# Two layers of normalise-and-convolve on one Trainium2 core: the second load of a pair moved ahead of the store of the odd chunk

## The chip, the cores and the metric

The kernel runs on one core of a Trainium2 chip. The metric is device time in microseconds (us), the median of the runs shown. The engines are named as the profile names them: PE is TensorE, PEld its weight loads, DVE is VectorE, ACT is ScalarE, POOL is GpSimd, SP is SyncE, which here issues every transfer.

## The reference

The input x has 16 images of 16 channels and 512 x 512 pixels, f32. Two layers of the same shape follow each other. Cut to what matters:

```
# layer 0: group norm, a 3x3 convolution whose kernel each image mixes for itself
pooled  = x.mean(axis=(2, 3))
routing = softmax(pooled @ fc_w.T + fc_b)          # per image, 3 experts
kernels = einsum('bn,noihw->boihw', routing, w_experts)
x = x + conv3x3(gn(x), kernels)                    # reflect padding, + bias
# layer 1: group norm, quantise with ONE maximum over all images, 3x3 convolution in integers
scale_input = max(abs(gn(x))) / 128
x = x + (conv3x3(round(clip(gn(x) / scale_input))) * (scale_input * scale_weight) + bias)
```

Layer 0 needs the statistics of a whole image before its first convolution, since the group norm and the mixing of the experts are folded into the weights. Layer 1 needs the maximum over all images, so layer 0 must be over first.

## The kernel before, in words

The program has two stages. The first does layer 0 for all 16 images and writes its result y to a DRAM tensor `mid`. The second reads `mid` back chunk by chunk, does layer 1 and writes `out`. The change lies in the first stage.

An image is cut into KC = 16 chunks of 32 rows, each a tile of 128 x 2056 f32 (1028 KB). The input of a whole image, and of four chunks of the next one, lies in `xs`. A chunk's convolution is 48 matmuls for an even chunk (`evens`, L458) and 96 for an odd one (`odds`, L476, two rounds of 48). The profile shows two matmul records for each, so 96 and 192. An odd chunk's matmuls read rows of its pair's even chunk too, so the slots of a pair of chunks come free together, when the odd one is convolved.

The engines in the first stage, image b being convolved, k its chunk, and the input of image b+1 arriving:

- PE convolves chunk k into one of two halves of PSUM (`acc`). Before chunk n it waits until ACT has moved chunk n-2 out.
- ACT moves a chunk out of PSUM into `y` (L388, which signals `y_done`) and then squares it (L393). `y` has two buffers, one for even and one for odd chunks. Ahead of L388, ACT waits on `mid_out[k % 2]` until the store of the chunk two before, out of the same buffer, has landed.
- DVE does in turn the maximum of a square (`greatest`, L689) and the statistics of an arriving chunk of the next image (`statistics`, L615, four instructions, which wait for the load to land). It does them in a fixed order written in the code: `greatest(k)`, then `statistics` of arriving chunk i = k+4. After k = 11 stand first the summary of the chunks so far (`early_means`, L625 and L626), then the statistics of i = 15, the last arriving chunk, then `late_means` (L632 to L638).
- PE has two small jobs for the next image inside the last chunks of this one. In the middle of chunk k = 14 it sums the statistics over partitions (L484, L485), for which it waits for DVE's L638, and for ACT's move of chunk 13. In the middle of chunk k = 15 it does L491, for which it waits for the mixed weights, the end of a chain on DVE, POOL and ACT that begins with the result of L485.
- SP issues the loads of x (`load_x`, L214), the stores of an even chunk (`store(b, d, 0)`, L238, two DMAs) and of an odd one (`store(b, d, 1)`, L245 and L249, six DMAs). Ahead of a store it waits for `y_done` of that chunk (L233).

SP's order for pair d of an image (chunks 2d and 2d+1) before the change: store of the even chunk; wait until both chunks of the pair are convolved (L258); load into the even chunk's slot; store of the odd chunk, behind its wait for ACT; load into the odd chunk's slot. All transfers of SP go through one queue. In an image, the load into the slot of chunk c is arriving chunk i = c+4 of the next image for c < 12. So pair d = 5 (c = 10 and 11) loads i = 14 and i = 15, the last two. Pairs 6 and 7 load the first four chunks of the image after next. In the last image the same places load chunks of `mid` (L269) for the second stage, into `xs` again.

Of the kernel before, what the change touches and what calls it, by code (L numbers as in the profile page):

```python
# [38 lines left out]
def conv_preact_pair(nc, x, ends, w_experts, fc, columns, w_int8, consts, out):  # L39
# [11 lines left out]
    with ExitStack() as ctx:  # L51
# [151 lines left out]
        with nc.Block() as block:  # L203

            @block.sync
            def _(sp):
# [3 lines left out]
                def load_x(b, i, odd):  # L210
                    sp.wait_ge(x_in[i % RING], 16 * (b * (KC // RING) + (i // RING + 1)))
                    sp.sem_inc(load_turn, 1)
                    c = chunk_of(i)
                    sp.dma_start(xs[:, slot_of(c, odd), :], x[b, c]).then_inc(x_in[i % RING], 16)  # L214

                def load_ends(b, odd):
                    sp.dma_start(ends_x[:, odd, :, :], ends[b]).then_inc(ends_in[odd], 16)
# [13 lines left out]
                def store(b, d, e):  # L231

                    sp.wait_ge(y_done, b * KC + (2 * d + e + 1 + AHEAD))  # L233
                    to = mid_pairs[b * (KC // 2) + d]
                    if e == 0:
                        for a in range(2):
                            rows = slice(2 * a * T, 2 * (a + 1) * T)
                            sp.dma_start(to[:, rows, a * HALF:(a + 1) * HALF].rearrange("h r w -> r h w"),  # L238
                                         y[rows, 0, :].rearrange("r (h w) -> r h w", h=2)).then_inc(mid_out[0], 16)
                    else:  # L240
                        for q in range(G):
                            a = 1 - q // 2
                            rows = slice(q * T, (q + 1) * T)
                            if q % 2 == 0:
                                sp.dma_start(to[:, rows, a * HALF:(a + 1) * HALF].rearrange("h r w -> r h w"),  # L245
                                             y[rows, 1, :].rearrange("r (h w) -> r h w", h=2)).then_inc(mid_out[1], 16)
                            else:
                                for h in range(2):
                                    sp.dma_start(to[h, rows, a * HALF:(a + 1) * HALF],  # L249
                                                 y[rows, 1, (1 - h) * HALF:(2 - h) * HALF]).then_inc(mid_out[1], 16)  # L250

                def image(b, odd, left):
                    for d in range(KC // 2):
                        store(b, d, 0)

                        for c in (2 * d, 2 * d + 1):
                            if c % 2 == 0:
                                sp.wait_ge(conv_done, 12 * KC * b + 24 * (d + 1))  # L258
                            if left > 1 or (left == 1 and c < KC - LEAD):
                                if c < KC - LEAD:  # L260
                                    load_x(b + 1, c + LEAD, 1 - odd)
                                else:
                                    load_x(b + 2, c - (KC - LEAD), odd)
                                    if c == KC - 1:
                                        load_ends(b + 2, odd)
                            elif left == 0:
                                if c < 2:
                                    sp.wait_ge(mid_out[c], SENT[c] * (KC // 2 + 1))
                                sp.dma_start(xs[:, c, 0:CW], mid_chunks[c]).then_inc(first_in, 16)  # L269
                            if c % 2 == 0:  # L270
                                store(b, d, 1)

                with sp.Fori(0, B // 2 - 1) as g:
                    image(2 * g, 0, 2)
                    image(2 * g + 1, 1, 2)
                image(B - 2, 0, 1)
                image(B - 1, 1, 0)

# [677 lines left out]
```

## Time and profile before

| what | us |
|---|---|
| median of 3 runs | 3384.44 (3383.95 to 3384.6) |
| the profiled execution | 3393.2 |
| its span | 3391.4 |
| first stage (about 60 to 1990 in the span) | about 1930 |
| second stage | about 1390 |
| PE busy / DVE busy / ACT busy | 2890.9 / 2559.5 / 1580.6 |

The profiled execution is 8.8 us longer than the median of the runs, and 1.8 us of it lie outside the span. Durations of this document come from the one profiled execution. DMA share is the mean busy share of the core's 16 DMA engines. PEclk is the granted clock of TensorE as a share of full speed (2.4 GHz). It has two levels, 1.2 and 2.4 GHz, and a value between is a mean over a stretch.

### The profile page before, as it was taken

How to read it: one execution, taken by the hardware profiler on the slowest of the kernel's cores; microseconds unless marked ns; L12 is line 12 of the kernel's file. 1: busy time of each engine (PE TensorE's matmuls, PEld its weight loads, DVE VectorE, ACT ScalarE, POOL GpSimd, SP SyncE). 2: the span in 40 equal slices, each digit the busy share in tenths (PEclk: the TensorE clock that was granted, in tenths of full speed). 3: DMA queues.
4: the chain of work that ended last, by engine and by line, in shares of the span. 5: the costliest groups of instructions: out<-in, count | busy, mean ns of one | idle time of the engine just before them, and what ended most of it. 6: DMA issues, size and time to landing. Idle time of an engine off the chain costs nothing.

```text
span 3391.4 us, 109986 instructions
## 1 busy us (share of the span) xinstructions
PE 2890.9 (85%) x46406; PEld 1086.8 (32%) x46406; DVE 2559.5 (75%) x2775; ACT 1580.6 (47%) x1057; POOL 134.0 (4%) x438
## 2 busy tenths in 40 slices
PE   2888898898898898989989868888888888888887
PEld 1333333333333333333333323332222222222222
DVE  7676666666666766776676359998888888888888
ACT  1555555554565555555555554443333333333332
POOL 1000000000000000000000000000000000000000
PEclk9999999999999999999999989999999999999999
DMA  7888888898898898888988858999999999999998
GB/s 303 280 285 259 289 281 268 282 307 265 270 320 264 277 310 271 286 284 286 299 287 282 265 197 341 426 417 384 383 377 382 381 381 386 381 380 380 383 383 335
DMA packets 194910, 1086.55 MB, mean 320 GB/s; under 512 B 29264, under 2 KB 29264, under 8 KB 96208
## 3 DMA queue, kind: packets, MB, share of 16 engines
q1 hardware_dynamic: 194512, 1080.78, 89.5%
q8 instruction: 307, 5.03, 0.6%
q14 instruction: 91, 0.75, 0.1%
HBM read 543.79 MB, written 536.87 MB: 319 GB/s over the span
## 4 chain that ended last, share of the span: by engine, by line
issue 51%; DMA 19%; PE 13%; DVE 9%; POOL 3%; ACT 3%; SPq 1%; DVEq 0%; POOLq 0%; ACTq 0%
DMA xs<-mid 18%; PE acc L572 5%; DVE xs L812 4%; PE acc L476 3%; DVE y L797 3%; ACT y L424 3%; PE acc L458 2%; POOL rstd L322 1%; PE acc L587 1%; PE acc L577 1%; POOL diff L317 1%; DMA xs<-in_x 1%; DVE bn L615 1%; SPq L285 1%; DVE xs L799 0%
## 5 line engine op out<-in xcount | busy, mean ns | idle before, releaser
L615 DVE BATCH_NORM_STATS2 bn<-xs 128x6 f32<-128x512 f32 x1024 | 631.2, 681 | 490.0 <-DMA xs<-in_x 488.5
L476 PE MATMUL acc<-xs,w 32*32 32x512 f32 x24480 | 918.3, 601 | 74.1 <-PE acc L476 50.9
L424 ACT ACTIVATE y<-xs,q_bias,q_scale 128x2048 f32 x256 | 536.0, 2094 | 847.1 <-DMA xs<-mid 730.4
L572 PE MATMUL acc<-xs,w 128*128 128x512 bf16 x3072 | 764.8, 401 | 153.5 <-DVE xs L812 144.4
L388 ACT ACTIVATE y<-acc,y_bias 128x2048 f32<-128x2048 f32 x256 | 503.5, 1967 | 731.7 <-PE acc L476 452.2
L458 PE MATMUL acc<-xs,w 64*32 64x512 f32 x12192 | 791.8, 618 | 44.1 <-issue 43.5
L812 DVE SCALAR_TENSOR_TENSOR xs<-acc,out_scale,xs 128x1024 f32 (+1 forms) x512 | 642.2, 1279 | 67.3 <-PE acc L587 65.1
L689 DVE TENSOR_REDUCE maxs<-squared 128x2048 f32 (+1 forms) x256 | 581.6, 2272 | 81.3 <-ACT squared L393 75.2
L476 PEld LDWEIGHTS acc<-xs,w 32*32 32x32 f32 x24480 | 398.3, 103 | 576.0 <-issue 505.3
L393 ACT ACTIVATE squared<-y,minus_mean 128x2048 f32<-128x2048 f32 x256 | 512.7, 2003 | 32.2 <-ACT y L388 5.8
L572 PEld LDWEIGHTS acc<-xs,w 128*128 128x128 bf16 x3072 | 290.9, 102 | 623.7 <-issue 325.8
L458 PEld LDWEIGHTS acc<-xs,w 64*32 64x32 f32 x12192 | 244.5, 109 | 509.1 <-issue 503.3
L797 DVE TENSOR_SCALAR y<-y 128x2048 f32<-128x2048 f32 x256 | 313.0, 1223 | 72.0 <-ACT y L424 68.4
L799 DVE TENSOR_SCALAR xs<-y 128x2048 bf16<-128x2048 f32 x256 | 314.8, 1230 | 8.8
L587 PE MATMUL acc<-xs,w 32*32 32x512 bf16 x3024 | 212.2, 376 | 62.0 <-PE acc L577 62.0
L577 PE MATMUL acc<-xs,w 32*32 32x512 bf16 x3024 | 212.5, 379 | 0.0
L587 PEld LDWEIGHTS acc<-xs,w 32*32 32x32 bf16 x3024 | 66.7, 90 | 207.9 <-issue 181.8
L317 POOL TENSOR_TENSOR diff<-xs 128x8 f32<-128x8 f32 x256 | 52.0, 203 | 1670.1 <-DVE bn L615 1670.1
L577 PEld LDWEIGHTS acc<-xs,w 32*32 32x32 bf16 x3024 | 55.7, 90 | 130.7 <-issue 103.5
L458 PE MATMUL acc<-ends_x,w 64*32 64x512 f32 x96 | 58.7, 753 | 35.3 <-issue 34.3
L398 ACT ACTIVATE expo<-logit 128x3 f32<-128x3 f32 x16 | 3.3, 204 | 179.1 <-DVE logit L660 179.1
L484 PE MATMUL acc<-spread,cst 128*128 128x48 f32 x32 | 7.8, 331 | 87.6 <-DVE spread L638 87.5
(91 smaller groups left out, 433.5 us busy)
## 6 DMA issues: line engine op xcount, KB each, us to landing
xs<-in_x SPq DMA_DIRECT2D x256, 1028.0 KB, 7.5
xs<-mid SPq DMA_DIRECT2D x256, 1024.0 KB, 14.4
out<-xs SPq DMA_DIRECT2D x256, 1024.0 KB, 12.4
mid<-y SPq DMA_DIRECT2D x256, 512.0 KB, 7.2
mid<-y SPq DMA_DIRECT2D x256, 256.0 KB
mid<-y SPq DMA_DIRECT2D x512, 128.0 KB
ends_x<-in_ends SPq DMA_DIRECT2D x16, 257.0 KB, 7.5
squared<-in_w_int SPq DMA_DIRECT2D x1, 864.0 KB, 4.7
```

The lines of the kernel that those rows point to most:

```text
L388: nc.scalar.activation(y[:, k % 2, :], acc[:, k % 2 * CW:(k % 2 + 1) * CW], ACT.Identity, bias=y_bias[:, odd:odd + 1]).then_inc(y_done, 1)
L393: nc.scalar.activation(squared[:, k % 2, :], y[:, k % 2, :], ACT.Square, bias=minus_mean[:, bass.ds(b, 1)], accum_out=squares[:, bass.ds(n ...
L424: nc.scalar.activation(y[:, u % 2, :], xs[:, j * RING + u, 0:CW], ACT.Identity, scale=q_scale[:, bass.ds(b, 1)], bias=q_bias[:, bass.ds(b, ...
L458: made = nc.tensor.matmul(acc[quadrant(q), at:at + W], w32[half, odd, dx * T:(dx + 1) * T], rows[:, dx:dx + W], start=(dx == 0), stop=(dx ...
L476: made = nc.tensor.matmul(acc[quadrant(2 - 2 * (q // 2) + (h ^ t % 2)), at:at + W], w32[quadrant(r), odd, (3 + dx) * T:(4 + dx) * T], rows ...
L572: nc.tensor.matmul(acc[:, at(a)], w8[:, tap:tap + P], far(a)[:, dx:dx + W], start=(dx == 0), stop=(dx == 2))
L587: made = nc.tensor.matmul(acc[to, at(a)], w8[r, EDGE + (3 + dx) * T:EDGE + (4 + dx) * T], far(a + 1)[r, dx:dx + W], start=False, stop=(dx ...
L615: last = nc.vector.bn_stats(bn[:, odd, i * G + a, :], rows[:, a, 1:W + 1])
L689: nc.vector.tensor_reduce(out=maxs[:, bass.ds(n, 1)], in_=squared[:, k % 2, :], axis=AX, op=ALU.max).then_inc(range_done, 1)
L797: nc.vector.tensor_scalar(y[:, u % 2, :], y[:, u % 2, :], QMAX, ROUND, ALU.min, ALU.add).then_inc(clipped_done, 1)
L799: nc.vector.tensor_scalar(q16[:, u * G:(u + 1) * G, 1:W + 1], y[:, u % 2, :].rearrange("p (b w) -> p b w", b=G), ROUND - QMAX, ROUND, ALU. ...
L812: nc.vector.scalar_tensor_tensor(out=kept, in0=made, scalar=out_scale[:], in1=kept, op0=ALU.mult, op1=ALU.add).then_inc(out_done, 1)
```

## The change

The store of the odd chunk leaves the inner loop and stands behind it. Per pair, SP now issues both loads as soon as the pair is convolved, then waits for ACT to move the odd chunk out, and issues its six DMAs.

```
                                 if c < 2:
                                     sp.wait_ge(mid_out[c], SENT[c] * (KC // 2 + 1))
                                 sp.dma_start(xs[:, c, 0:CW], mid_chunks[c]).then_inc(first_in, 16)
-                            if c % 2 == 0:
-                                store(b, d, 1)
+                        store(b, d, 1)
```

This is SP's order in the first pair of the loop, before: from the wait for the pair's convolution to the first DMAs of the odd chunk's store. ISA and REGISTER_ALU rows are waits and counters, and the names in brackets are the semaphores waited for.

```order
L211 ISA [waits conv_done]
L214 ISA [waits x_in0]
L214 DMA xs<-in_x 128x2056
L233 REGISTER_ALU
L245 ISA [waits y_done]
L245 DMA mid<-y 32x2x1024
L249 ISA
L249 DMA mid<-y 32x1024
```

The same place now:

```order
L211 ISA [waits conv_done]
L214 ISA [waits x_in0]
L214 DMA xs<-in_x 128x2056
L214 ISA [waits x_in1]
L214 DMA xs<-in_x 128x2056
L233 REGISTER_ALU
L245 ISA [waits y_done]
L245 DMA mid<-y 32x2x1024
```

The second load now stands ahead of the wait for the odd chunk of y, and all six DMAs of its store behind it.

The end of the same pair on SP, before: the last DMA of the odd chunk's store, then what leads to the next even chunk's store.

```order
L249 ISA
L249 DMA mid<-y 32x1024
L214 ISA [waits x_in1]
L214 DMA xs<-in_x 128x2056
L233 REGISTER_ALU
L238 ISA [waits y_done]
L238 DMA mid<-y 64x2x1024
```

And now:

```order
L249 ISA
L249 DMA mid<-y 32x1024
L233 REGISTER_ALU
L238 ISA [waits y_done]
L238 DMA mid<-y 64x2x1024
```

The load is gone from between the two stores. The bytes and the number of DMAs per pair are the same, and no other engine's instructions change their order.

## Rows read from the trace of the kernel before

**Rows 1.** The page: busy time and share of the span.

```profile
span 3391.4 us, 109986 instructions
PE 2890.9 (85%) x46406; PEld 1086.8 (32%) x46406; DVE 2559.5 (75%) x2775; ACT 1580.6 (47%) x1057; POOL 134.0 (4%) x438
```

**Rows 2.** Windows: a stretch of each stage (PEclk, DMA share, GB/s last).

```profile
1000.00:1500.00 500.00, 448.56 (x9688) 174.65 (x9678) 341.11 (x446) 269.54 (x207) 32.60 (x111) 0.97 0.88 285
2100.00:3391.00 1291.00, 1087.69 (x8561) 384.14 (x8558) 1147.21 (x949) 490.68 (x235) 0.00 (x0) 0.95 0.98 384
```

**Rows 3.** Groups by line, 60 to 2000 us: busy, mean ns | idle before, releasers.

```profile
L615 DVE BATCH_NORM_STATS2 bn<-xs 128x6 f32<-128x512 f32 x960 | 591.8, 681 | 488.2 <-DMA xs<-in_x 487.1 <-DVE y_bias L683 0.2
...
L491 PE MATMUL acc<-sums_of_x,w 128*32 128x3 f32 x192 | 8.8, 174 | 23.2 <-DVEq L671 23.2
...
L484 PE MATMUL acc<-spread,cst 128*128 128x48 f32 x30 | 7.2, 326 | 34.7 <-DVE spread L638 34.6
```

**Rows 4.** Timeline of DVE, end of image 9: start, duration, idle before.

```profile
1254.13 2.47 DVE L615 BATCH_NORM_STATS2 bn<-xs 128x6 f32<-128x512 f32 x4 [2.45 <-DMA xs<-in_x]
1256.52 2.27 DVE L689 TENSOR_REDUCE maxs<-squared 128x2048 f32 x1
...
1260.19 0.22 DVE L626 SCALAR_TENSOR_TENSOR st_early<-st_early 128x1 f32<-128x1 f32 x1
1261.39 2.47 DVE L615 BATCH_NORM_STATS2 bn<-xs 128x6 f32<-128x512 f32 x4 [0.98 <-DMA xs<-in_x]
...
1265.24 0.23 DVE L638 TENSOR_SCALAR spread<-cst,st 128x16 f32<-128x16 f32 x1
```

**Rows 5.** Timeline of PE, the two small jobs in image 9.

```profile
1265.52 0.42 PE L484 MATMUL acc<-spread,cst 128*128 128x48 f32 x2 [1.82 <-DVE spread L638]
...
1274.69 0.51 PE L491 MATMUL acc<-sums_of_x,w 128*32 128x3 f32 x12 [0.76 <-DVEq L671]
```

**Rows 6.** Timeline of SP, pair 5 of image 9: its issues.

```profile
1245.83 0.40 SPq L214 DMA_DIRECT2D xs<-in_x  x1
1247.73 0.38 SPq L245 DMA_DIRECT2D mid<-y  x1
...
1252.92 0.49 SPq L214 DMA_DIRECT2D xs<-in_x  x1
1253.75 1.42 SPq L238 DMA_DIRECT2D mid<-y  x2
```

**Rows 7.** Timeline of DVE at the same place, images 2 and 3.

```profile
417.46 2.47 DVE L615 BATCH_NORM_STATS2 bn<-xs 128x6 f32<-128x512 f32 x4 [3.38 <-DMA xs<-in_x]
...
537.52 0.22 DVE L626 SCALAR_TENSOR_TENSOR st_early<-st_early 128x1 f32<-128x1 f32 x1
537.78 2.47 DVE L615 BATCH_NORM_STATS2 bn<-xs 128x6 f32<-128x512 f32 x4
```

**Rows 8.** Windows around the loads of pair 5 of image 9 (columns as Rows 2).

```profile
1232.60:1236.00 3.40, 3.40 (x73) 1.65 (x72) 3.40 (x5) 2.82 (x2) 0.20 (x1) 1.00 0.65 166
...
1250.00:1254.10 4.10, 4.10 (x117) 1.75 (x106) 1.68 (x1) 2.37 (x2) 0.00 (x0) 1.00 1.00 341
```

**Rows 9.** Windows over L484 to the next chunk, images 9 and 13 (columns as Rows 2).

```profile
1263.00:1271.00 8.00, 6.17 (x89) 2.19 (x85) 5.82 (x15) 1.04 (x2) 2.93 (x2) 0.79 0.91 312
1740.00:1748.00 8.00, 6.16 (x129) 2.65 (x131) 6.29 (x16) 1.71 (x2) 2.52 (x2) 1.00 0.94 319
```

**Rows 10.** Timeline of PE, L491 in image 13.

```profile
1752.10 0.51 PE L491 MATMUL acc<-sums_of_x,w 128*32 128x3 f32 x12 [2.46 <-DVEq L671]
```

**Rows 11.** Timeline of ACT, chunk 13 of image 9: its move out of PSUM.

```profile
1259.85 1.97 ACT L388 ACTIVATE y<-acc,y_bias 128x2048 f32<-128x2048 f32 x1 [4.06 <-PE acc L476]
```

**Rows 12.** Timeline of PE, an even chunk in mid-image.

```profile
1367.04 5.40 PE L458 MATMUL acc<-xs,w 64*32 64x512 f32 x96
```

**Rows 13.** Waits, 60 to 2000 us: us in total, times, longest.

```profile
ACT y L388 <- DMA mid<-y: 6.5, 4, 1.8
```

**Rows 14.** The page: DMA issues, median us from issue to landing last.

```profile
xs<-in_x SPq DMA_DIRECT2D x256, 1028.0 KB, 7.5
```

## The prediction

> **What bounds the kernel now.** The page says that PE is busy 85% of the span and no other engine more than 75% [rows 1]. The windows split this by stage. In mid first stage PE is busy 448.6 of 500 us and the DMA engines 88%, at 285 GB/s; the second stage moves 384 GB/s at a share of 0.98 and runs no line of the diff [rows 2]. So the change can act in the first stage only, on PE or on something PE waits for. PE has about 10% of idle time there, so next come the groups by line, to see which waits of PE a transfer could end. Two stand out: L484, ahead of which PE idles 34.7 us in all for DVE's L638, and L491 with 23.2 us [rows 3]. Both are the small jobs for the next image, and happen in 15 images (image 15 has no next one). Their supplier DVE is itself idle 487.1 us ahead of L615, for loads of x [rows 3]. Most of that idle time costs nothing; the part ahead of the last arriving chunk does not, because L484 hangs on it. So the timeline of DVE there is the view to read.
>
> In image 9 the statistics of i = 14 begin at 1254.13, when its load lands. The maximum of chunk 11 and the early summary follow, which end at 1260.19 + 0.22 = 1260.41. Then DVE idles 0.98 us until the load of i = 15 lands, does its statistics at 1261.39, and ends L638 at 1265.24 + 0.23 = 1265.47 [rows 4]. PE starts L484 at 1265.52 after 1.82 us of idling [rows 5]. The chain is tight from the landing of the last load to PE.
>
> Why does that load land then? SP issued i = 14 at 1245.83 and i = 15 only at 1252.92, since the wait for ACT and six DMAs of the odd store stand between [rows 6]. The landings are 1261.39 - 1254.13 = 7.26 us apart, like the issues (7.09).
>
> **The change part by part.**
>
> *The second load leaves earlier.* Nothing is removed or added: per pair two loads of 1028 KB and eight store DMAs, as before. The load of i = 15 is issued after that of i = 14, at about 1246.4, instead of 1252.92. The queue is full there (DMA share 1.00, 341 GB/s [rows 8]), so it lands one load's transfer behind i = 14: 1.053 MB / 341 GB/s = 3.1 us, at about 1257.2. DVE gets there at 1260.41, so the wait ahead of the last statistics goes whatever the rate, unless that transfer takes over 6.3 us.
>
> What it gives per image is that idle time: 0.98 us in image 9 [rows 4], 3.38 in image 2, and 0.04 in image 3 (537.78 against 537.52 + 0.22), where DVE was the limit already [rows 7]. Read so in all 15 images, from 0.04 to 3.38 us, it sums to 16.4 us. It passes on to PE in full, if PE waits at L484 as long; PE waits 34.7 us there in all [rows 3], and image by image at least as long as DVE idles. **First term: -16.4 us.**
>
> *The load before it, i = 14, may land earlier too.* It is issued at the same point as before. But i = 13 now goes out 6 us sooner, into a stretch where the DMA engines are busy only 0.65 of 3.4 us [rows 8], that is with 0.35 x 3.4 = 1.2 us unused. If all of that is filled and none given back later, the queue ahead of i = 14 is 1.2 us shorter, and the whole DVE chain too. If it is given back, nothing. Bounds 0 and 1.2 us for each of 15 images. I take 0.3, near the lower end, because the queue is at 1.00 right before i = 14 lands, and a stage that moves a fixed number of bytes at PE's pace keeps its idle share and only moves it. **Second term: -4.5 us** (bounds 0 and -18).
>
> *L491, and the clock.* The chain from L485 to L491 begins when L484 does, so it moves with it: from L484 to L491 it is 1274.69 - 1265.52 = 9.17 us [rows 5]. A shorter stall could also keep PE's clock up. Over the 8 us at L484 the granted clock is 0.79 in image 9 and 1.00 in image 13 [rows 9]; 0.21 x 8 = 1.7 us is what the lower level (1.2 GHz) costs in PE work, after PE had stood still before L484. But L491 waits 0.76 us in image 9 [rows 5] and 2.46 in image 13 [rows 10], 1.7 more: what the clock gives is handed back to the chain of the mixed weights. So fewer drops of the clock are worth **0**, with L491's total growing instead. The cover is that chain; without it each drop avoided would be worth up to 1.7 us.
>
> *The odd store stands behind the second load.* Its six DMAs are issued at the same times, about 2 us after the pair is convolved (1247.73 [rows 6]), but a load more is ahead of them. Before: i = 14 lands at 1254.13, the store's 1.05 MB follow, 3.1 us, so about 1257.2. Now about 1260.3. Waiting for it is ACT's move of chunk 13 out of PSUM, at 1259.85 [rows 11], so that move would start some 0.4 us late. Behind it on ACT is only its own square. PE needs the half of PSUM for chunk 15, an even chunk's 5.40 us later [rows 12]; the move takes 1.97 [rows 11], so 3.4 us of lateness is free. And at the middle of chunk 14, PE waits for this move as well as for L638: it ends at 1261.82, or 1262.2 if late, and L484 would now leave at about 1264.2. Covered. Today ACT waits for stores of y 6.5 us in the whole stage, in 4 places [rows 13]; this will grow tenfold or more, at **0** for PE. If the cover were gone, 0.4 us on 120 pairs would cost 48 us.
>
> *The even store* has the same bytes ahead of it as before, in another order: 0. *The end of the stage*: the last odd store lands a load later and the last loads of `mid` earlier; between the last maximum and the second stage lies a serial chain over all engines that neither ends: 0.
>
> The sum is -16.4 - 4.5 = -20.9 us. Against the profiled execution that is 3393.2 - 20.9 = 3372.3. That execution is 8.8 us above the median of the runs, so against the median: 3384.4 - 20.9 = **3363.5**, say 3364 us, 0.6% faster.
>
> *A rule that speaks against it.* The profile has 7.5 us as the median from issue to landing of a load [rows 14], since it queues. The Trainium skill, in DMA: Bandwidth & Descriptors, in the anatomy of one DMA, gives a transfer about 2 us fixed plus its bytes at 436 GB/s, as an estimate from the page 4.4 us for this load. By that the load of i = 15 would have landed at 1257.3 even before the change, DVE would never have waited for it, and the sum would be 0. The trace disagrees, with 8.5 us of flight (1252.92 to 1261.39) and a wait at its end.
>
> **The rivals.**
>
> *No change (3384, 3378 to 3391), chance 0.18.* The wait ahead of i = 15 goes, but i = 14 lands later by as much, because its queue is now fed differently, or PE turns out to be held at L484 by something else, or DMA rates fall a little with reads and writes in bursts of two. For it: 16 us are a small sum over 15 places, and PE's idle time is mostly elsewhere. Against: the chain from landing to PE is tight in the rows. The page's rule above would end here too.
>
> *Slower, at about 3410 (3392 to 3440), chance 0.11.* The odd store is the late one. It lands so late that ACT's move of the odd chunk exceeds the free 3.4 us, and PE stops for PSUM. The point from which it decides: the store must land 2.6 (1259.85 - 1257.2) + 3.4 = 6.0 us later than today, against 3.1 expected. That asks for a load and store at half of today's rate, or for six DMAs whose issue stalls behind the two loads. At 0.4 us beyond that on all of some 120 pairs, +48 - 21 = +27, 3411. Against: the queue moves the same bytes and no more.
>
> *Much faster (3342 to 3350), chance 0.08.* The unused DMA time is really filled (the second term at its bound, -18), and the clock's gain is kept at some of the boundaries: -16.4 - 18 = -34, 3350, less 1.7 us for up to 5 images.
>
> **How the numbers follow.** The forecast, 3350 to 3378, has 0.63. A measurement here tells 0.2%, about 7 us, from no change. Faster by over that: 0.63 + 0.08 = 0.71. Within: 0.18. Slower: 0.11. The range holds 8 in 10 if it reaches from the bound of the second term, 3350, to past no change: 3350 to 3386.
>
> **What would show it.** Right: DVE's idle time ahead of the last L615 of an image near 0.04 in all images; L484's total down from 34.7 to about 15; L491's up from 23.2; two L214 issues 0.6 us apart at each pair; the wait of ACT for mid<-y well above 6.5 us, without a new wait of PE for ACT. The second term shows in the time from an issue of i = 14 to its statistics, 8.3 us in image 9 now. Wrong: a row of PE waiting for ACT's L388 with tens of us, or a DVE that waits for i = 14 by as much longer.

## The result

The changed kernel ran in 3347.74 us (median of 4, 3346.37 to 3358.21), against 3384.52 for the kernel before (median of 4). The ratio is 0.9893, with a 95% interval of 0.9869 to 0.9917: 36.8 us faster, where 20.9 were forecast. The median is 2.3 us below the lower end of the forecast's range (3350 to 3386).

A second measurement of the same two kernels gave 0.9905 (0.9871 to 0.994), some 32 us; it is f1 below. Both intervals lie wholly below 1. The forecast ratio, 0.994, is above the first and at the very edge of the second.

The profiled execution took 3346.37 us, with this page and the same window as in [rows 1, 2]:

```profile
span 3344.6 us, 109986 instructions
PE 2880.9 (86%) x46406; PEld 1082.7 (32%) x46406; DVE 2553.1 (76%) x2775; ACT 1580.6 (47%) x1057; POOL 133.5 (4%) x438
```

```profile
1000.00:1500.00 500.00, 447.50 (x9662) 174.59 (x9650) 344.52 (x457) 269.44 (x208) 32.67 (x112) 0.99 0.86 284
```

PE does the same work in a shorter span, and its granted clock in this window rose from 0.97 to 0.99. The lines of this kernel are one lower behind the edit (L614 was L615, L483 was L484, L490 was L491, L387 was L388). In the text I keep the numbers of before. The groups that answer to [rows 3], and ACT's move out of PSUM, 60 to 2000 us:

```profile
L387 ACT ACTIVATE y<-acc,y_bias 128x2048 f32<-128x2048 f32 x256 | 503.5, 1967 | 742.4 <-PE acc L475 499.4 <-PE acc L457 239.4 <-DMA mid<-y 3.6
...
L614 DVE BATCH_NORM_STATS2 bn<-xs 128x6 f32<-128x512 f32 x960 | 591.1, 680 | 462.8 <-DMA xs<-in_x 460.9 <-DVE y_bias L682 0.2
...
L490 PE MATMUL acc<-sums_of_x,w 128*32 128x3 f32 x192 | 9.2, 175 | 36.0 <-DVEq L670 36.0
...
L483 PE MATMUL acc<-spread,cst 128*128 128x48 f32 x30 | 6.3, 292 | 5.2 <-DVE spread L637 5.2
```

PE's wait ahead of L484 fell from 34.7 to 5.2 us, and the one ahead of L491 rose from 23.2 to 36.0. ACT's wait for stores of y did not grow: 3.6 us, where it was 6.5 [rows 13].

The end of image 9 shows how. First DVE, to be read beside [rows 4]:

```profile
1216.89 2.47 DVE L614 BATCH_NORM_STATS2 bn<-xs 128x6 f32<-128x512 f32 x4 [4.45 <-DMA xs<-in_x]
1219.28 2.27 DVE L688 TENSOR_REDUCE maxs<-squared 128x2048 f32 x1
1221.47 1.45 DVE L624 BATCH_NORM_AGGREGATE st_early<-bn 128x2 f32<-128x288 f32 x1
1222.95 0.22 DVE L625 SCALAR_TENSOR_TENSOR st_early<-st_early 128x1 f32<-128x1 f32 x1
1223.20 2.47 DVE L614 BATCH_NORM_STATS2 bn<-xs 128x6 f32<-128x512 f32 x4
...
1227.06 0.23 DVE L637 TENSOR_SCALAR spread<-cst,st 128x16 f32<-128x16 f32 x1
```

The last statistics follow at once behind the early summary. Next SP, beside [rows 6]: both loads leave within 1.41 us, and the six DMAs of the store are all out by 1215.87.

```profile
1210.88 1.41 SPq L214 DMA_DIRECT2D xs<-in_x  x2
1212.79 0.37 SPq L245 DMA_DIRECT2D mid<-y  x1
...
1215.05 0.82 SPq L249 DMA_DIRECT2D mid<-y  x2
1218.11 2.08 SPq L238 DMA_DIRECT2D mid<-y  x2
```

From the issue of the first load to its statistics it is 1216.89 - 1210.88 = 6.0 us. Before it was 8.3. This is the part that the forecast had nearly at nothing. Last PE and ACT there, beside [rows 5, 10, 11]:

```profile
1227.34 0.42 PE L483 MATMUL acc<-spread,cst 128*128 128x48 f32 x2 [1.37 <-DVE spread L637]
```

```profile
1236.51 0.51 PE L490 MATMUL acc<-sums_of_x,w 128*32 128x3 f32 x12 [2.46 <-DVEq L670]
```

```profile
1223.76 1.97 ACT L387 ACTIVATE y<-acc,y_bias 128x2048 f32<-128x2048 f32 x1 [3.60 <-DMA mid<-y]
```

The move of chunk 13 did wait for the store here: PE had begun the next chunk at 1223.16, so ACT was 0.6 us late, near the forecast's 0.4.

**The boundary step by step.** The same four steps were read in all 15 image boundaries: from the start of ACT's move of chunk 11 (pair 5 is convolved) to the statistics of i = 14, to those of i = 15, to L484, to L491. Means in us; "11 to 15" is from ACT's move of chunk 11 to that of chunk 15, and the first stage runs from ACT's first to its last move.

| profile of | to i = 14 | to i = 15 | to L484 | to L491 | 11 to 15 | first stage |
|---|---|---|---|---|---|---|
| before | 7.40 | 7.37 | 4.14 | 9.20 | 32.54 | 1912.1 |
| changed | 5.68 | 6.31 | 4.66 | 8.85 | 30.69 | 1881.2 |
| changed, again (f1) | 5.62 | 6.31 | 4.54 | 8.85 | 30.66 | 1887.6 |
| pair 5 only (e1) | 7.10 | 6.31 | 4.45 | 8.97 | 31.86 | 1909.7 |
| pair 4 only (e9) | 6.07 | 7.90 | 4.38 | 9.14 | 31.83 | 1912.6 |
| pairs 4 and 5 (e3) | 5.41 | 6.31 | 4.82 | 8.69 | 30.18 | 1879.6 |
| all but pair 5 (e2) | 5.87 | 8.15 | 4.41 | 9.15 | 32.57 | 1916.9 |
| pairs 0 to 3 (e4) | 7.31 | 7.49 | 4.36 | 9.17 | 32.67 | 1916.0 |
| before, early summary (e6) | 7.73 | 7.12 | 4.24 | 9.22 | 32.66 | 1936.9 |
| changed, early summary (e5) | 5.90 | 4.64 | 6.25 | 8.19 | 29.73 | 1877.6 |
| the same, again (f2) | 5.56 | 4.63 | 6.38 | 7.89 | 28.98 | 1863.2 |

In 15 boundaries the change takes 25.8 us off the first step and 15.9 off the second, gives 7.8 back in the third, where PE itself now comes last more often, and takes 5.3 off the fourth. That makes 39.2, but from chunk 11 to chunk 15 only 27.7 us remain. The other 11.5 are lost behind L491: from there to ACT's move of chunk 15 it took 66.3 us in all before and 77.8 now (80.1 in f1), and of this stretch TensorE now spends 27.1 us at its lower clock level (30.5 in f1), where it was 6.5. Between L484 and L491 it is the reverse: 44.5 us at the lower level before, 0.2 now.

The whole first stage is 30.9 us shorter in these two profiles, and 24.5 in f1. One profile is a weak measure of a stage, though. The part of the first stage that lies outside the 15 boundaries took 1421 to 1435 us in ten of the eleven profiles of the table, and 1447 in e6. So "11 to 15" is the better column, and the last one is good to some 10 us at best.

### The profile page after: what moved, and what is told of

Read it like the earlier page. It is cut to its first block, busy times and chain, and to the rows that moved or that the text cites. A ratio compares the mean times of both kernels' runs of the same rounds, so it can differ in the third digit from the quotient of the medians.

```text
span 3344.6 us, 109986 instructions
## 1 busy us (share of the span) xinstructions
PE 2880.9 (86%) x46406; PEld 1082.7 (32%) x46406; DVE 2553.1 (76%) x2775; ACT 1580.6 (47%) x1057; POOL 133.5 (4%) x438
## 4 chain that ended last, share of the span: by engine, by line
issue 51%; DMA 17%; PE 14%; DVE 9%; POOL 4%; ACT 3%; SPq 1%; DVEq 0%; POOLq 0%; ACTq 0%
DMA xs<-mid 16%; PE acc L571 5%; DVE xs L811 4%; PE acc L475 4%; DVE y L796 3%; PE acc L457 3%; ACT y L423 2%; POOL rstd L321 1%; PE acc L586 1%; PE acc L576 1%; POOL diff L316 1%; DMA xs<-in_x 1%; DVE bn L614 1%; SPq L284 1%; DVE xs L798 0%
## 5 line engine op out<-in xcount | busy, mean ns | idle before, releaser
L475 PE MATMUL acc<-xs,w 32*32 32x512 f32 x24480 | 963.3, 607 | 87.2 <-PE acc L475 49.8
L614 DVE BATCH_NORM_STATS2 bn<-xs 128x6 f32<-128x512 f32 x1024 | 630.6, 680 | 464.8 <-DMA xs<-in_x 462.5
L571 PE MATMUL acc<-xs,w 128*128 128x512 bf16 x3072 | 753.6, 397 | 149.9 <-DVE xs L811 140.9
L387 ACT ACTIVATE y<-acc,y_bias 128x2048 f32<-128x2048 f32 x256 | 503.5, 1967 | 742.4 <-PE acc L475 499.4
L457 PE MATMUL acc<-xs,w 64*32 64x512 f32 x12192 | 748.0, 601 | 21.8 <-issue 21.4
L457 PEld LDWEIGHTS acc<-xs,w 64*32 64x32 f32 x12192 | 237.1, 107 | 460.2 <-issue 453.9
L483 PE MATMUL acc<-spread,cst 128*128 128x48 f32 x32 | 7.0, 300 | 58.4 <-DVE spread L637 58.4
```

Source lines behind the costliest of these rows:

```text
L387: nc.scalar.activation(y[:, k % 2, :], acc[:, k % 2 * CW:(k % 2 + 1) * CW], ACT.Identity, bias=y_bias[:, odd:odd + 1]).then_inc(y_done, 1)
L457: made = nc.tensor.matmul(acc[quadrant(q), at:at + W], w32[half, odd, dx * T:(dx + 1) * T], rows[:, dx:dx + W], start=(dx == 0), stop=(dx ...
L475: made = nc.tensor.matmul(acc[quadrant(2 - 2 * (q // 2) + (h ^ t % 2)), at:at + W], w32[quadrant(r), odd, (3 + dx) * T:(4 + dx) * T], rows ...
L571: nc.tensor.matmul(acc[:, at(a)], w8[:, tap:tap + P], far(a)[:, dx:dx + W], start=(dx == 0), stop=(dx == 2))
L614: last = nc.vector.bn_stats(bn[:, odd, i * G + a, :], rows[:, a, 1:W + 1])
```

## The experiments

All ratios are to the kernel before, run beside the changed one, with a 95% interval. Repeated runs of one kernel were up to 1.5% apart here, so the conclusions rest on the ratios and on the table above together.

### Which pairs make the gain

The loop of the changed kernel, with the new order in a chosen set of pairs only; for pair 5:

```
-                            if c % 2 == 0:
+                            if c % 2 == (d in (5,)):
                                 store(b, d, 1)
```

> Only pair 5 of each image issues both loads first, the other seven keep the order of before. Theory A (the gain is made at the 15 image boundaries, in the chain from the load of i = 15 over DVE to L484): the step from the statistics of i = 14 to those of i = 15 falls from 7.37 us on average to 6.31, DVE's own time, 16 us in all; the statistics of i = 14 begin as before (7.4 us after the pair is convolved); the median falls by about 16 us, to 3368. Rival B (every pair gains a little, because the queue is fed earlier): one eighth of the 37 us, 3380.

Measured: 0.9948 (0.9917 to 0.9979), that is 17.6 us, with an interval from 7 to 28. The step to i = 15 is 6.31 us on average, as expected, and the one to i = 14 nearly unmoved. In the profile 10.2 us of it arrive at ACT's move of chunk 15, and the first stage is only 2.4 us shorter.

> All pairs but pair 5 issue both loads first. Theory A: the statistics of i = 14 still begin 1.7 us earlier than before, since i = 13 left earlier in pair 4, but i = 15 still leaves behind the odd store, so DVE waits for it again; whether i = 15 also lands earlier, with a shorter queue ahead of it, decides between 0 and -26 us: I expect half, about 3370. Rival B: seven eighths of the whole, 3352.

Measured: 0.9986 (0.9954 to 1.0017), no change that can be told. The statistics of i = 14 do begin 1.5 us earlier, but i = 15 now comes 8.15 us behind them instead of 7.37. Half of what was gained is lost at once, and nothing of the rest is seen in the median, or from chunk 11 to chunk 15 (32.57 us, 32.54 before). My guess of 3370 was too much.

> Only pairs 4 and 5 issue both loads first. Theory A: the whole gain, 3348 to 3352, with i = 14 beginning 5.7 us after the pair is convolved and i = 15 6.31 us behind it, as in the changed kernel. Rival B: a quarter of it, 3375.

Measured: 0.9932 (0.9898 to 0.9965), some 23 us, less than the whole gain that was expected. The steps at the boundary, and the first stage in the profile (1879.6 us), are near those of the changed kernel. The profiled execution was a short one of its kernel, 3354.4 us against a median of 3371.4. The intervals of e3 and of both measurements of the changed kernel overlap, so whether the other pairs add something can't be told from the times.

> Only pairs 0 to 3 issue both loads first, none next to the end of an image. Theory A: no change, 3384 (3380 to 3388), and the statistics of i = 14 as before. Rival B: half of the gain, 3366.

Measured: 1.0004 (0.9971 to 1.0037). Half the pairs with the new order, and nothing.

These four settle the place: rival B, a little from every pair, falls with e2 and e4, whose intervals leave out the 3352 and 3366 us that it asked for. They also show what the two loads are to each other. The wait ahead of L484, from the groups by line of e1, e2 and e3:

```profile
L484 PE MATMUL acc<-spread,cst 128*128 128x48 f32 x30 | 6.3, 292 | 12.1 <-DVE spread L638 12.1
```

```profile
L484 PE MATMUL acc<-spread,cst 128*128 128x48 f32 x30 | 7.0, 320 | 24.6 <-DVE spread L638 24.6
```

```profile
L484 PE MATMUL acc<-spread,cst 128*128 128x48 f32 x30 | 6.3, 292 | 2.3 <-DVE spread L638 2.3
```

Of the 34.7 us, pair 5 alone leaves 12.1, all the others together 24.6, and pairs 4 and 5 leave 2.3.

One more set of pairs was run later: pair 4 alone, `d in (4,)`.

> Only pair 4 issues both loads first, so i = 13 leaves early and i = 15 late, as in e2_all_but_5. The second term alone: the statistics of i = 14 begin 1.5 to 2 us earlier than before (7.4), those of i = 15 7.5 to 8.2 us behind them, and the sum of the two is at most 1 us per image shorter: ratio 0.9975 to 1.000. Rival, that an earlier i = 14 moves the whole chain: 0.992.

Measured: 1.0002 (0.9977 to 1.0027). i = 14 begins 1.3 us earlier, i = 15 follows 0.5 us further behind. So an earlier i = 14 by itself gives nothing that the times show: the load of i = 15 is still behind the store, and the two steps together are only 0.8 us shorter. The profiles show a little more. Summed over the 15 boundaries, L484 starts 8.4 us earlier behind the move of chunk 11 in e9, and 7.1 in e2, with the same order in pairs 4 and 5. By chunk 15 e9 has 10.6 us and e2 nothing; of that difference of 11.0 us, 9.6 lie behind L491, where e2 spends 23.5 us at the lower clock level and e9 3.4. Where the store is out of the way as well, an earlier i = 14 counts: against pair 5 alone, pairs 4 and 5 together shorten the step to i = 14 by 1.7 us per boundary, and the time from chunk 11 to chunk 15 by 1.7 us, 25 in all. The ratios, 0.9932 and 0.9948, are too near each other to confirm it by themselves.

### What sets the boundary now

The summary of the first twelve chunks (`early_means`, 1.67 us on DVE) stands between the statistics of i = 14 and of i = 15, but needs neither. It can go one chunk up, where DVE idles for the load of i = 14:

```
-                            if k == KC - LEAD - 1:
+                            if k == KC - LEAD - 2:
                                 base = image_base(b + 1)
                                 early_means(b + 1, 1 - odd, base)
```

On the kernel before:

> The same edit of DVE's order on the kernel before, SP's order untouched. If the landing of i = 15 is what ends the wait there (as the rows say in 12 of 15 images): DVE idles 1.67 us longer ahead of it and nothing is gained, ratio 1.000, at most 0.9985. Rival, that DVE's own time is the limit at the boundary before as well: 0.993, as much as in the changed kernel.

Measured: 1.0004 (0.9979 to 1.0029). A shorter DVE chain gives nothing there: the step to i = 15 stays above 7 us, since it ends with a landing. (The first stage of this profile is 25 us longer than before, with the same boundaries. It is also the profile with the most time at the lower clock level in that stage, 133 us against 109 before.)

On the changed kernel:

> The changed kernel, with the summary of the first 12 chunks (L625, L626, 1.67 us) done one chunk earlier, where DVE idles for the load of i = 14 anyway. If the chain over DVE to L484 and L491 is what is left at the boundaries: the statistics of i = 15 begin 4.65 us behind those of i = 14 instead of 6.31, the wait ahead of L491 falls from 36 us to about 15, the whole by 15 to 25 us, to a ratio of about 0.983 to before. Rival, that the boundary is PE's own now: no change to the changed kernel, 0.989.

Measured: 0.985 (0.9815 to 0.9885). The step to i = 15 fell to 4.64 us, as expected, and the wait ahead of L491 to 21.6, where 15 was expected. Later it ran once more, beside the changed kernel itself:

> The changed kernel as it is, beside the two below. If the 37 us are the change's: ratio 0.989 again, within 0.003. The first stage about 31 us shorter than before in the profile; the second stage, whose code is the same, within the spread of the others (1384 to 1392 us from its first L424 to the end), not at the 1375 us of the first profile.

> The changed kernel with the early summary one chunk earlier, again, now beside the changed kernel: 0.003 to 0.006 below its ratio if the chain over DVE still sets the boundary there; no difference if it is PE's own.

Measured: changed kernel 0.9905 (0.9871 to 0.994), median 3360.07; with the early summary 0.988 (0.985 to 0.9911), median 3349.22. So the change's ratio came again, its first stage was shorter by 24.5 us and not by 31, and its second stage took 1383.8 us. The groups of the second profile, f2:

```profile
L491 PE MATMUL acc<-sums_of_x,w 128*32 128x3 f32 x192 | 8.6, 173 | 18.3 <-DVEq L671 18.2
...
L484 PE MATMUL acc<-spread,cst 128*128 128x48 f32 x30 | 6.3, 292 | 0.0
```

The wait ahead of L484 is gone, and that ahead of L491 is 18.3 us, 7.2 of it in front of the very first image. Both measurements of the time put this version below the changed kernel, but side by side the difference is 0.0025, less than the 0.003 to 0.006 expected, and the intervals overlap. In the profiles it is plainer: from chunk 11 to chunk 15 it takes 29.73 and 28.98 us, against 30.69 and 30.66. The edit that did nothing before shortens the boundary now: the chain over DVE became the limit only when the landing stopped being it.

One further cut, the maximum of chunk 12 moved from ahead of the variance to behind the totals, where DVE waits for POOL:

```
-                    greatest(n + KC - 4, KC - 4)
                     variance(b + 1, base)
                     totals(b + 1, 1 - odd, base)
+                    greatest(n + KC - 4, KC - 4)
```

> As e5_after_early10, and the maximum of chunk 12 (L689, 2.27 us) moved from ahead of the variance to behind the totals, where DVE idles about 2 us for POOL's power. If the chain from L485 to L491 sets the boundary: L484 to L491 falls from 8.9 us on average to 7.8, which is PE's own time, the wait ahead of L491 goes nearly to the 7 us of the first image, and the median lies another 5 to 15 us below e5, ratio 0.980. Rival: nothing beyond e5.

> The same and the maximum of chunk 12 behind the totals, again: within 0.001 of f2_early10_again, since L484 to L491 was 8.2 us in both, and both below the changed kernel.

Measured: 0.9841 (0.9804 to 0.9877) and 0.9886 (0.9857 to 0.9915), no different from the version without it. L484 to L491 took 8.2 us in both profiles and not the 7.8 hoped for; without the edit it was 8.19 and 7.89. In its old place the maximum runs while DVE waits for L485, which now comes late for PE's own reasons. In its new one it takes 2.29 us, where DVE idled about 2.1 for POOL, so it holds the chain up a little. The further gain did not come.

### How much lateness of the odd store is free

The store of the odd chunk was moved one place further, behind the even store of the next pair:

```
                         store(b, d, 0)
+                        d > 0 and store(b, d - 1, 1)
...
-                            if c % 2 == 0:
+                            if c % 2 == 1 and d == KC // 2 - 1:
                                 store(b, d, 1)
```

> Both loads first, and the odd chunk's store later still: behind the even store of the next pair, some 6 us later. The cushion theory: the odd store lands about 16 to 17 us after its pair is convolved, 3 us after ACT wants the buffer; ACT's wait for mid<-y rises from 4 us to some 300, but PE, which has 3.4 us to spare, loses little: a ratio of 0.99 to 1.005. Rival, that any lateness of ACT reaches PE: 3 us in each of some 110 pairs, +330 us, 1.09.

Measured: 1.117 (1.1132 to 1.1207), 3791 us. Neither theory said this: the cushion theory had it within 1.005, and its rival, nearer, at 1.09, with another cause. ACT's waits, from 60 to 2000 us, and its timeline:

```profile
ACT y L388 <- DMA mid<-y: 836.9, 89, 11.0
...
PE acc L476 <- ACT y L388: 234.4, 66, 4.9
```

```profile
1118.36 1.97 ACT L388 ACTIVATE y<-acc,y_bias 128x2048 f32<-128x2048 f32 x1 [9.27 <-DMA mid<-y]
...
1122.46 1.95 ACT L388 ACTIVATE y<-acc,y_bias 128x2048 f32<-128x2048 f32 x1
...
1135.93 1.97 ACT L388 ACTIVATE y<-acc,y_bias 128x2048 f32<-128x2048 f32 x1 [9.31 <-PE acc L458]
```

```profile
1124.58 1.41 SPq L238 DMA_DIRECT2D mid<-y  x2
1126.23 1.60 SPq L245 DMA_DIRECT2D mid<-y  x1
...
1132.15 0.97 SPq L249 DMA_DIRECT2D mid<-y  x2
```

The profile puts the third idle time down to PE, whose matmuls had in fact ended by about 1130.4; by the updates of the store's semaphore its last part landed at 1135.83, and the move began 0.1 us later. So the way round is: the odd chunk is moved out at 1118.36, the even one behind it on ACT until 1124.41, only then may SP issue the even store and behind it the six odd DMAs, which land at 1135.83 and release the next odd move at 1135.93. That is a closed loop of 17.57 us, and no part of it waits for PE. The pair takes as long as the loop, whatever PE has to spare: over the whole stage the median from one odd move to the next is 17.66 us, where it was 13.87 before, and the mean is 3.1 us longer, which in 127 pairs makes the 395 us or so that were lost. It is the period that counts, not the 3.4 us between two points of one round.

## Why the prediction was right or wrong

**The place: right.** L484 and the chain from the last load to it made the gain, shown by e1, e3 and e4. DVE's idle time ahead of the last statistics is 0.03 or 0.04 us in all 15 boundaries of the changed kernel.

**The first term, -16.4: right as far as L484.** The step from i = 14 to i = 15 fell by 15.9 us in sum, and with pair 5 alone L484 started 15.8 us earlier in sum. That it passes to the end in full is not shown: pair 5 alone measured 17.6 us in the medians, but with an interval from 7 to 28, and 10.2 from chunk 11 to chunk 15 of its profile.

**The second term, -4.5 with a bound of -18: this is the step that failed.** The statistics of i = 14 begin 25.8 us earlier in sum, 1.72 per image. I had bounded it by 1.2 us, the unused DMA time of a single window [rows 8]. That window was the wrong thing to read: what a load waits for is the queue at the moment of its issue. Three microseconds around that issue, kernel before (1244.6 to 1247.6) and changed (1209.7 to 1212.7), image 9:

```profile
1244.60:1247.60 3.00, 3.00 (x76) 1.05 (x56) 0.87 (x2) 1.97 (x1) 0.00 (x0) 1.00 0.98 361
```

```profile
1209.70:1212.70 3.00, 3.00 (x71) 0.96 (x56) 2.75 (x2) 1.97 (x1) 0.20 (x1) 1.00 0.75 171
```

Before, the load of i = 13 had not landed when i = 14 was issued (1247.0 against 1245.83), the even store's last part landed 4.4 us behind that issue, and the engines moved 361 GB/s. Now i = 13 had landed 3.1 us ahead of the issue, the last of the even store follows 1.6 us behind it, and the engines move 171 GB/s. I had written that a stage at PE's pace "keeps its idle share and only moves it". That was true, and the point. Over the pairs of the first stage, the mean DMA share in the microsecond that begins with the issue of a pair's first load fell from 0.69 to 0.20. The idle time moved to where the next load wants it. The median flight of the first load of a pair fell from 7.14 to 5.26 us, that of the second rose from 7.51 to 8.50. That it is pair 4's order which does this to i = 14 is shown by e9 (1.3 us earlier) and e2 (1.5), against e1 (0.3) and e4 (0.1).

A better bound lay in the trace of before: its shortest flight of a load was 4.91 us, so at most some 7.14 - 4.91 = 2.2 us per image, 33 in all, as an estimate. The Trainium skill, in DMA: Bandwidth & Descriptors, in the anatomy of one DMA, gives about 2 us plus bytes at 436 GB/s for a transfer issued from GpSimd, from which 4.4 us is an estimate for this load. SP issues the loads here, and the shortest flight in the changed kernel was 4.74 us, near it. For the loaded queue the figure was rightly refused.

**Adding the terms: wrong in kind.** They are not a sum. Up to L484, pair 5 alone gave 15.8 us, pair 4 alone 8.4, and both together 35.6 (e3). Without the first, most of the second is lost, since the load of i = 15 still leaves behind the store. In the changed kernel they came to 41.7 us on DVE's side, and there the cap mattered that the forecast named but did not use, PE's 34.7 us ahead of L484: 7.8 us came back in the third step.

**The rival that came nearest.** 3347.74 lies in the range of "much faster" (3342 to 3350), which had a chance of 0.08. Half of its mechanism was right: the idle DMA time was filled, and beyond its bound of 18 us. The other half was not, as the next part shows.

**The clock at nothing: not isolated, and not the whole account.** The forecast had fewer drops, with the gain handed back in L491's wait. The time at the lower clock level in the first stage fell from 109 to 61 us (89 in f1), and the wait ahead of L491 rose by 12.8 us (8.8 in f1). In image 9 L491 waits 2.46 us now with the clock kept, 0.76 before with a drop. What the forecast left out is that a drop can follow L491 instead, where no wait covers it: behind L491 20.6 us more are spent at the lower level, and the stretch is 11.5 us longer. In f2, where the wait ahead of L491 is half as long, none of that stretch is at the lower level, and it takes 67.8 us, near the 66.3 of before. But the length of that wait alone does not decide it: it is 27.0 us in e2 and 26.0 in e9, with 23.5 and 3.4 us at the lower level behind it. What brings these drops stays open, and no run changed the clock alone.

**The odd store: right that it costs PE nothing, wrong in how and in how safe.** By the updates of its semaphore it lands 10.27 us after the end of the odd move, in the median, where it was 8.25: 2.0 us later, not 3.1. ACT's wait did not grow tenfold but stayed at some 4 us, because most pairs take longer than the fastest, and ahead of the odd move the median margin is still 1.80 us (3.82 before). The slow rival's point of decision, 6.0 us, added PE's spare time as if lateness were paid once. In e7 the store landed 7.4 us later after the move than before. By that rule 1.4 us per pair would have been lost, some 170 us; it was 3.1 per pair, some 395. The loop in the changed kernel is 1.97 + 10.27 = 12.2 us, and the pair's median is 14.1. So by this estimate some 1.9 us are free now in a median pair, and little in the fastest, 12.5 us, where the forecast left 2.9 (6.0 less the 3.1 expected).

**The even store at nothing:** it lands 7.64 us after the end of its move instead of 9.33.

**What stays open.** The boundaries explain 27.7 us, in f1 28.1. The medians differ by 36.8 in the first measurement and by about 32 in the second (0.9905). In the first profile of the changed kernel the second stage, whose code is the same, took 1375.4 us from its first L424, against 1390.2 before and 1382.5 to 1392.3 in all the other profiles, f1 at 1383.8 among them. It also had the least time at the lower clock level there, 109 us against 114 to 143 in the others. So that profile's span holds some 8 us or more that a repeat did not show, and a part of the 36.8 may be luck. Whether a few microseconds of the median are real beyond the boundary can't be told at this scatter.

## What to carry to other kernels

When transfers of one queue change places, price each by the queue that it meets at its own issue, and read the window right there; the transfer that wasn't moved may gain more than the one that was. Find the chain to which a landing belongs, and mend the two loads at its end together: most of what an earlier one gives is lost while the next one holds. Before calling lateness free, go once round the buffer that it delays, and compare that loop with the period.

## What the runs showed of the hardware that I had not expected

SP's issue of a DMA does not take a fixed time: in e7 two small ones at 1128.02 took 3.22 us together, in the changed kernel two of the same shapes 0.82 at 1215.05. What makes the difference is not shown; the DMA share was near full in both places, 0.96 and 0.98.

In the profile of e7 the granted clock of TensorE, over the first window of [rows 2], was 0.89, where it was 0.97, and PE's busy time per matmul rose with it (48.3 against 46.3 ns), though no PE wait for ACT was longer than 6.8 us:

```profile
1000.00:1500.00 500.00, 385.73 (x7980) 152.69 (x7980) 280.88 (x367) 220.04 (x169) 25.31 (x88) 0.89 0.79 237
```

Waits of ACT for a store can thus lower PE's clock too. In e7 the loop set the pace without PE, so what the lower clock cost there is not shown.
